# An LSTM layer by fixed-point sweeps: x's second block made ready before the first sweep, with zero products in the wait, squares moved to later sweeps, and y's last transposes moved ahead of the guard's products

## The edit

x's second block is now the second load of the SyncE queue, and one half of Wx takes its old place in ScalarE's queue. TensorE fills the time between its first and second block with 46 zero products of 128 columns and, after the second block's transposes, 20 more; it starts the first unit's products only when both blocks were copied. Both copies of the second block, and the start of the last unit's Z, come before the first sweep. ScalarE's squares for the guard and `act_low_H` move to other turns, three of the squares to the end. The last transposes of y come ahead of some of the guard's products.

```diff
+WARM = [46, 20]
...
+    def pe_keep_warm(at, times):
+        for _ in range(times):
+            nc.tensor.matmul(at[:, 0:P], zeros[:, 0:P // 2].bitcast(BF16), zeros[:, 0:P // 2].bitcast(BF16),
+                             start=True, stop=True, skip_group_check=True)
...
-    def pe_change_squares(pe):
+    def pe_change_squares(pe, n, sweeps):
         pe.wait_ge(main.gate_done[1][0], gates_by(SWEEPS))
-        for n, sweeps in enumerate((range(LOW_TO + 1, SWEEPS - 2), [SWEEPS - 2])):
-            pe_gram(n, n == 0, [...])
+        pe_gram(n, n == 0, [...])
...
@@ sync @@
-            load_x(sp, 0)
-            for k in range(KD):
-                load_wx(sp, IF, k)
+            for b in range(BLOCKS):
+                load_x(sp, b)
+            load_wx(sp, IF, 0)
             load_wh(sp, 0)
@@ scalar @@
-            load_x(act, 1)
+            load_wx(act, IF, 1)
...
             act_start_z(act, *UNITS[2], [G, O, I, F])
+            act_x_high(act, 1)
+            act_xT(act, 1)
...
-                if following == turns[0]:
-                    act_x_high(act, 1)
-                    act_xT(act, 1)
...
-                if following == turns[1]:
-                    act_start_z(act, *UNITS[-1], [G, O])
-                if now in turns[4:6]:
-                    act_x_squares(act, turns.index(now) - 4)
-                if now in turns[8:10]:
-                    act_wh_squares(act, turns.index(now) - 8)
-                if now in turns[12:14]:
-                    act_wh_squares(act, 2 + turns.index(now) - 12)
-                if now and turns.index(now) - 2 in range(LOW_FROM * 4, LOW_FROM * 4 + 4):
-                    act_low_H(act, *turns[turns.index(now) - 2][1:])
-            for b in range(BLOCKS):
-                act_y(act, main, b)
+                if now and now[0] == LOW_FIRST[0] and now[2] == 0 or now and now[0] == LOW_FIRST[1] and now[2] == 1:
+                    act_low_H(act, *now[1:])
+                if now in [(CHEAP + 1, 0, 1), (CHEAP + 1, 1, 1)]:
+                    act_x_squares(act, now[1])
+                if following == turns[-1]:
+                    act_wh_squares(act, 0)
+            act_y(act, main, 0)
+            act_wh_squares(act, 1)
+            act_y(act, main, 1)
+            for n in range(2, 4):
+                act_wh_squares(act, n)
@@ vector @@
                     dve_wx_high(dve, half, k)
+            dve_start_z(dve, *UNITS[-1], [G, O])
@@ tensor @@
             pe_transpose_x(pe, 0)
             pe.wait_ge(bT_copied, 1)
+            pe.wait_ge(zeros_made, 1)
+            pe_keep_warm(XT_BANK[1], WARM[0])
+            pe_transpose_x(pe, 1)
+            pe.wait_ge(xT_copied, 1)
+            pe_keep_warm(XT_BANK[0], WARM[1])
+            pe.wait_ge(xT_copied, BLOCKS)
+            pe_clear_z(pe, *UNITS[-1], z_cleared)
             for b, c in UNITS:
-                if (b, c) == UNITS[1]:
-                    pe_transpose_x(pe, 1)
-                if (b, c) == UNITS[2]:
-                    pe.wait_ge(xT_copied, BLOCKS)
-                    pe_clear_z(pe, *UNITS[-1], z_cleared)
...
             pe_y(pe, main, SWEEPS, 0, 1)
-            pe_change_squares(pe)
+            pe_change_squares(pe, 0, range(LOW_TO + 1, SWEEPS - 2))
             pe_y(pe, main, SWEEPS, 1, 0)
+            pe_change_squares(pe, 1, [SWEEPS - 2])
+            pe_y(pe, main, SWEEPS, 1, 1)
             pe_wx_squares(pe)
-            pe_y(pe, main, SWEEPS, 1, 1)
             pe_flag(pe, main)
```

More of the change, by code:

```diff
@@ L342, in pe_gram @@
         mm.then_inc(squared, 1)
-    def pe_change_squares(pe):
+    def pe_change_squares(pe, n, sweeps):
         pe.wait_ge(main.gate_done[1][0], gates_by(SWEEPS))
-        for n, sweeps in enumerate((range(LOW_TO + 1, SWEEPS - 2), [SWEEPS - 2])):
-            pe_gram(n, n == 0, [sent(m, c, slice(2 + r * P, 2 + (r + 1) * P)) for m in sweeps for c in range(C)
-                                for r in range(ROWS)])
+        pe_gram(n, n == 0, [sent(m, c, slice(2 + r * P, 2 + (r + 1) * P)) for m in sweeps for c in range(C)
+                            for r in range(ROWS)])
     def pe_wx_squares(pe):
```

## The computation

```python
def lstm_forward(x, h0, Wx, Wh, b):          # x (8, 512, 256), h0 (8, 256), Wx and Wh (256, 1024)
    xW = jnp.einsum('ntd,dg->ntg', x, Wx) + b
    def step(carry, xw_t):
        prev_h, prev_c = carry
        a = xw_t + prev_h @ Wh
        i, f, o = sigmoid(a[:, :Hd]), sigmoid(a[:, Hd:2*Hd]), sigmoid(a[:, 2*Hd:3*Hd])
        g = jnp.tanh(a[:, 3 * Hd:])
        next_c = f * prev_c + i * g
        next_h = o * jnp.tanh(next_c)
        return (next_h, next_c), next_h
    ...
return x + lstm_forward(x, cond, Wx, Wh, b)
```

## Baseline

| | us |
|---|---|
| median of 3 timed runs | 116.89 (116.5 to 116.94) |
| the profiled execution, its time | 117.08 |
| its span, slowest core (core 6) | 115.3 |
| spans of cores 0 to 7 | 114.2, 113.3, 112.9, 114.1, 113.2, 112.2, 115.3, 114.0 |
| mean granted TensorE clock of cores 0 to 7 | 0.985, 0.989, 1.0, 0.985, 1.0, 1.0, 0.978, 0.985 |
| core 6: busy PE, DVE, ACT | 88.4, 100.0, 88.9 |
| x's second block, from issue to landing | 9.7 |
| x's first block, from issue to landing | 3.7 |

### Profiler output for the unedited kernel

One profiled execution on the slowest core, in us unless ns is written; L12 is line 12 of the kernel. 1 busy time (PEld: TensorE's weight loads), 2 busy tenths in 40 slices (PEclk: granted clock), 3 DMA queues, 4 the chain that ended last, 5 costly groups with the idle time before them and its releaser, 6 DMA issues.

```text
span 115.3 us, 1992 instructions; the slowest of 8 cores (112.2 to 115.3 us)
## 1 busy us (share of the span) xinstructions
PE 88.4 (77%) x657; PEld 63.3 (55%) x658; DVE 100.0 (87%) x246; ACT 88.9 (77%) x224; POOL 4.1 (4%) x29
## 2 busy tenths in 40 slices
PE   5706899938986874999888888986689886759940
PEld 1303646624765553787666666775457764445830
DVE  0573368899999999959999999999999999998992
ACT  0582597769999896779997889886688999999520
POOL 7000320000000000000000000000000000000000
PEclk9999999999999998599999999999999999999997
DMA  2996200000000000000000000000000000000031
GB/s 83 207 337 181 104 0 0 0 0 11 0 0 0 0 0 0 6 0 0 0 0 0 6 3 0 0 0 0 3 6 0 0 0 0 0 6 0 0 123 62
DMA packets 2266, 3.27 MB, mean 28 GB/s; under 512 B 456, under 2 KB 1488, under 8 KB 2256
## 3 DMA queue, kind: packets, MB, share of 16 engines
q1 hardware_dynamic: 1536, 1.84, 6.0%
q10 hardware_dynamic: 720, 1.32, 3.3%
HBM read 2.63 MB, written 0.52 MB: 27 GB/s over the span
## 4 chain that ended last, share of the span: by engine, by line
DVE 44%; ACT 22%; PE 14%; DMA 8%; issue 8%; ACTq 1%; DVEq 0%
DVE cell L475 15%; DMA x_rows<-x 8%; DVE product L463 6%; PE Z L278 6%; ACT gates L393 5%; PE Z L883 5%; DVE H L491 4%; ACT gates L390 4%; DVE H_int L487 4%; ACT tanh_cell L414 3%; ACT forget L409 3%; DVE delta L516 3%; ACT gates L396 3%; ACT tanh L414 2%; PE Z L291 1%
## 5 line engine op out<-in xcount | busy, mean ns | idle before, releaser
L278 PE MATMUL Z<-delta,wh_round 128*128 128x256 f16 x352 | 47.9, 281 | 13.7 <-DVE delta L503 4.9
L278 PEld LDWEIGHTS Z<-delta,wh_round 128*128 128x128 f16 x352 | 32.7, 100 | 27.0 <-DVE delta L503 8.2
L390 ACT ACTIVATE gates<-Z 128x256 f32<-128x256 f32 (+1 forms) x52 | 20.2, 388 | 7.3 <-PE Z L278 5.0
L463 DVE TENSOR_TENSOR product<-gates 128x256 f16<-128x256 f16 (+1 forms) x40 | 13.7, 342 | 6.7 <-ACT gates L396 6.4
L396 ACT ACTIVATE gates<-Z 128x512 f16<-128x512 f32 x24 | 14.6, 610 | 1.3 <-PE Z L883 1.2
L475 DVE TENSOR_TENSOR_SCAN cell<-gates,cell,product 128x256 f32<-128x256 f16 (+1 forms) x20 | 15.0, 749 | 0.1
L414 ACT ACTIVATE tanh_cell<-cell 128x256 f32<-128x256 f32 x28 | 11.8, 421 | 3.6 <-DVE cell L475 3.3
L475 DVE TENSOR_TENSOR_SCAN cell<-gates,product 128x256 f32<-128x256 f16 (+1 forms) x20 | 13.7, 687 | 0.1
L399 ACT ACTIVATE gates<-Z 128x768 f32<-128x768 f32 x16 | 13.0, 813 | 0.0
L414 ACT ACTIVATE tanh<-cell 128x256 f16<-128x256 f32 x24 | 10.2, 426 | 3.3 <-DVE cell L475 3.0
L883 PE MATMUL Z<-x_high,wx_high 128*128 128x256 f16 x32 | 7.4, 418 | 3.9 <-DVE wx_high L522 3.9
(11 more groups left out here) (90 smaller groups left out, 121.0 us busy)
## 6 DMA issues: line engine op xcount, KB each, us to landing
wx<-Wx SPq DMA_DIRECT2D x2, 256.0 KB, 6.0
wx<-Wx ACTq DMA_DIRECT2D x2, 256.0 KB, 6.3
wh<-Wh SPq DMA_DIRECT2D x1, 512.0 KB, 7.8
wh<-Wh ACTq DMA_DIRECT2D x1, 512.0 KB, 10.4
x_rows<-x SPq DMA_DIRECT2D x1, 256.0 KB, 3.7
x_rows<-x ACTq DMA_DIRECT2D x1, 256.0 KB, 9.7
out<-y_rows SPq DMA_DIRECT2D x1, 256.0 KB, 2.6
out<-y_rows SPq DMA_DIRECT2D x2, 128.0 KB, 1.8
```

The lines of the kernel that those rows point to most:

```text
L278: mm = nc.tensor.matmul(z_of(b, target, g), gate_w(w, k, g, target), moved, start=False, stop=True, skip_group_check=True)
L390: nc.scalar.activation(gate_of(tiles, b, c, G), z_of(b, c, G), ACT.Tanh, scale=DOWN).then_inc(s.gate_done[b][c], 1)
L463: nc.vector.tensor_tensor(out=made, in0=gate_of(tiles, b, c, I), in1=gate_of(tiles, b, c, G), op=ALU.mult).then_inc(s.product_made[b][c], 1)
```

## Forecast, written ahead of the run

Waits, ScalarE copies and slow TensorE bound the kernel until about 19 us, then VectorE. Opening gain 0 to 0.3 us plus about 0.9 less hidden part, squares cancelling, end 0: about 0.7 us less, 116.2 us, range 115.2 to 117.0.

## Measured

The kernel now needs 2.1% more time.

| | before | after |
|---|---|---|
| median of 10 timed runs each, same chip, us | 116.86 (116.46 to 117.39) | 119.49 (118.44 to 119.76) |
| ratio, 95% interval | | 1.021 (1.018 to 1.024) |
| profiled execution: time, span of the slowest core | 117.08, 115.3 | 119.4, 117.6 |
| spans of the eight cores | 112.2 to 115.3 | 113.7 to 117.6 |

The change made the kernel 2.6 us slower. All ratios are estimated from the runs in the chip's usual, faster state and differ by up to 0.004 from the quotients of the medians. The first view is the cores of the changed kernel: span, and mean granted clock of TensorE.

What follows compares the result with a forecast made beforehand.

Steps and rivals of the forecast that it cites:

- The squares' own term: ScalarE's squares: fewer in early sweeps give 0.1 us, more in later sweeps take as much.
- VectorE's chain ends the kernel: Kernel's end: y's earlier copies and squares finish just ahead of VectorE's weighing; gain 0, perhaps 0.1 us lost.
- Two terms: Opening, before the first unit: x's first transposes end at 5.55 us; 46 zero products take 3.0 to 5.3, likely 4.2.
- the way to slower: Opening: zero products all slow or Wx part past 12 us, first unit slips another 1 us, 117.6 us; slower 0.13.
- stretches of a lower granted clock would stay: Later in the kernel: a stretch at a lower granted TensorE clock stays on some cores; no size given.
- the forecast sign: Whole kernel: faster, by about 0.7 us on the slowest core; chance of over 0.5% faster 0.55.
- The opening's sum: Up to the early products: fast cores gain 0 to 0.3 us, one like the slowest about 0.9 us more.

## Afterwards

### Why the prediction was wrong

**The main cause.** The kernel became 2.6 us slower (119.49 against 116.86 us) mainly because, on five of eight cores, TensorE reached the meeting of all engines at the program's end 2.2 to 2.8 us late. The flag is the guard's last computed number; a branch that follows it decides whether more sweeps must run. Flag to end was 1.68 us on every core before and 3.87 to 4.53 us on those five. The time goes into that branch: on TensorE it took 2.36 to 3.08 us on the five cores and 0.46 on the other three, and a block of 16 KB of instructions is fetched in it. That these are TensorE's instructions is read from the count: the queue has a packet more when TensorE's stream alone grows by 132 instructions. Where the stream is as long but the end short, that block comes 2.2 to 4.7 us ahead of the flag; with the shorter streams no sixth block is fetched before the end. Two parts of the change make the long end only together. The 66 zero products add 132 instructions, so one block more is needed, and near the end. With y's last transposes ahead of Wx's squares it is asked for later, on three cores in the guard's last wait and on five only at the branch. Four runs cross the two parts. The changed kernel with 17 wide products instead of 66 narrow ones had an end of 1.68 us on all cores and took 117.29 us (1.004 times the kernel before). The changed kernel with the old order at the end had 1.68 to 1.80 us on all cores and took 117.75 us (1.005 times). The kernel before with 132 idle instructions stayed at 116.25 us (0.998 times). The kernel before with these and the new order had the long end on seven cores and took 119.95 us (1.023 times).

The Trainium skill, in the page "Runtime: NRT & Kernel Launch", section "Instruction fetch mechanics", says that each engine's sequencer fetches its instructions in blocks of 16 KB, 256 instructions, through a queue of its own, and that a taken branch to a block that is not at hand stalls until it is fetched. The trace agrees: 16 KB packets on q8, one for every 234 to 288 begun TensorE instructions up to the fifth on core 0 of the changed kernel, one more with 132 more instructions, and a branch of 2.36 to 3.08 instead of 0.46 us when one starts behind the flag. The section also says that the cost of crossing a block is mostly hidden. That holds where the block was fetched ahead of the flag: with one crossing more the kernel before took 0.998 times its time.

Why the fetch is asked for later in the new order is not shown. In the old order it comes within 0.25 us of the sequencer's wait for y's last transposes, on all 16 cores of the two runs. The sequencer is ahead of the engine there: that wait is about instruction 1,494 of its stream, when the engine has begun 1,459 to 1,471, and the engine itself makes no pause. In the new order this wait is about instruction 1,462, and no fetch comes there; the next wait, the guard's last, is about instruction 1,499. But a pause at that place is not enough either: all cores wait there for 2.2 us, and only three of eight in the changed kernel fetch the block in that time. Why these three do is not known. Nor is it shown whether the late block holds the branch's target or only what follows in order.

**The second cause.** The prediction said of ScalarE's moves only that "fewer squares in early sweeps give 0.1, more in later ones take as much". The step that failed is that `act_low_H`, which makes the 16-bit h of sweep 4 for a small correction and was moved in the same lines, was not priced at all. In sweep 6 it now ends only as the products that read it begin. TensorE takes its instructions in order: on core 2 it waited for it twice in sweep 6, 1.1 and 1.2 us, and the main products stand behind these. Sweeps 6 and 7 grew from 6.63 and 6.63 to 7.22 and 7.51 us. With low_H alone put back they took 6.63 and 6.82 us, and the kernel 118.44 us, 1.014 times the kernel before instead of 1.021. Sweeps 4 and 5 then took 0.3 us more than in the changed kernel, so the net cost of the move was about 1.0 us. The squares' own term was undersized: 0.3 us is left in sweeps 7 and 8, where x's squares now lie, against the forecast 0.1, and sweep 1, which they left, is 0.2 us shorter (7.04 to 6.85 us), against 0.1. Neither was tested by itself.

**The end of the kernel.** The prediction said that VectorE's chain ends the kernel, so that y's new order is worth 0, with perhaps 0.1 lost. Up to the flag this was right: from the last scan to the flag it took 6.23 us before and after. The new order was even a condition of the squares' move, as with the old order of y the weighing waited 0.5 us for ScalarE's last squares and the flag came 0.4 us later. The step that failed is the next one, and it is the largest: the chain ends at the flag, but the span does not, and the time behind it was taken as fixed. It was 1.68 us before and became 3.87 to 4.53 us on five cores.

**The opening.** The first unit was forecast to start near 12.1 us and end near 13.2, and the second unit's product to start at 15.2. On the slowest core they were 11.95, 13.3 and 15.03 us, and sweep 1 starts 0.8 us earlier in the median of the cores. Two terms were off against each other on that core: x's first transposes ended at 5.1 instead of 5.55 us, and the 46 zero products took 4.9 instead of 4.2 us. They, and not the load, set the start of the second block's transposes: x's second block had landed at 6.4 to 8.4 us on the eight cores and its transposes began at 8.7 to 9.6 us. Fewer zero products were not tried. The last part of Wx was ready at 12.65 us on the slowest core and held four products back by 0.3 us; over the cores this wait was 0 to 1.2 us, and the second unit's product started at 14.55 and 14.64 us where there was none and at 15.35 us where it was longest. It was named as part of the way to slower, and is small beside the two causes above. The expectation that stretches of a lower granted clock would stay held too: on four cores such a stretch, at 1.2 instead of 2.4 GHz, fell into sweep 4, which took 6.9 to 7.3 us there and 5.9 on the others. It does not explain the loss: the changed kernel with both costs removed had such a stretch in sweep 4 on six cores and was not slower than the kernel before.

**Sum.** Without the two costs the forecast sign comes out: with wide zero products and low_H early the kernel took 116.19 us against 116.42, a ratio of 0.995 (0.991 to 0.999), near the 0.994 that 116.2 against 116.89 meant, though the medians alone give 0.998. The opening's sum came out near its forecast, partly because two of its terms missed in opposite ways; the squares were undersized; and two things that the diff held were not priced.

### What to carry to other kernels

Fillers are instructions too: to keep TensorE busy, use few and wide products, not many narrow ones, and look at the instruction queue and at the stretch behind the last computing instruction after every change in the length or order of an engine's stream. When several lines move together, price each: a small piece of work that TensorE reads in order must be ready ahead of it, or all behind it waits (made about 9 us ahead it cost no wait, made just ahead it cost 1.1 us twice). A program that ends in a branch has an end that is not fixed: compare flag to end on all cores, as the median core may hide it.

### What the runs showed of the hardware

A 16 KB block of TensorE's instructions that is fetched behind the guard's flag costs 2.2 to 2.8 us, nearly all in one branch (2.36 to 3.08 instead of 0.46 us in the changed kernel); the packet itself took 0.9 to 1.4 us. Whether it is fetched in time can differ between cores that run the same program: 3.87 to 4.53 us on five cores, 1.75 to 1.80 us on three. And 132 instructions without work, in places where TensorE waits anyway, cost nothing measurable (ratio 0.998, 0.994 to 1.001). A stretch at 1.2 instead of 2.4 GHz costs 1.0 to 1.4 us where it falls into sweep 4; in the profiled executions it did so on one core in the kernel before (on three others it fell into sweep 1 and cost 0.5 us), on four cores in the changed kernel and on six in the one with wide zero products and low_H early. What places it was not tested.
